# Layer-0 attention: maxima rows placed by two DMAs a phase instead of eight, their split moved to GpSimd, a lag of 39 steps

### What does this kernel compute?

```python
x = L0_attn_x                                   # 1 x 1024 x 256
xn = _layernorm(x)
# layer-0 attention: 16 heads of 16, RoPE on Q and K, causal
scores = einsum('bhqd,bhkd->bhqk', Q, K) / sqrt(16)
probs = softmax(where(causal, scores, -inf))
s = (probs @ V) @ Wo.T + bo
x = x + s * silu(ffn0(xn))
...
# layer 1: grouped-query attention and a mixture of experts, the same pattern
```

### What does the change do?

The head index of the partial maxima is permuted so that even heads come first, and the parts are ordered by side (even or odd heads), part, head. `qz` gets the shape [half, pair, 512] behind the partitions, so one DMA fills two neighbouring rows of one side for two pairs of heads. The split of the negated maxima moves from the vector queue to the gpsimd queue, in four operations instead of two. LAG goes from 37 to 39.

```diff
-            return (qz if b < 2 else kz)[:, 4 * (b % 2):4 * (b % 2) + 4, tok(t)]
+            at = slice(4 * (b % 2), 4 * (b % 2) + 4)
+            return qz[:, t * P // HALF, at, t * P % HALF:t * P % HALF + P] if b < 2 else kz[:, at, tok(t)]
...
-    LAG = 37
+    LAG = 39
...
-        neg_parts = s.sb("a0_neg_parts", [P, 2, 2 * HG * QBLOCKS], F32R)
+        neg_parts = s.sb("a0_neg_parts", [P, 2, 2, 2, HG // 2 * QBLOCKS], F32R)
...
+        def by_side(hh):
+            return hh % 2 * HG // 2 + hh // 2
...
-                    for hh in range(HG):
-                        pair, rows = where(p, hh)
-                        for n in range(2):
-                            at = n * HG * QBLOCKS + hh * QBLOCKS
-                            row = rows.start + 3 * DH0 + n
-                            sp.dma_start(f32(qz[row:row + 1, pair, c * HALF:c * HALF + HALF]),
-                                         m_rows[at:at + QBLOCKS, p % 2, :]).then_inc(m_placed[p % 2], 16)
+                    for side in range(2):
+                        row = 64 * side + 3 * DH0
+                        sp.dma_start(f32(qz[row:row + 2, c, HG // 2 * g:HG // 2 * (g + 1), :]),
+                                     m_rows[HG * QBLOCKS * side:HG * QBLOCKS * (side + 1), p % 2, :])\
+                            .then_inc(m_placed[p % 2], 16)
...
-                        pe.wait_ge(m_placed[p % 2], 16 * 2 * HG * (p // 2 + 1))
+                        pe.wait_ge(m_placed[p % 2], 16 * 2 * (p // 2 + 1))
...
-                    pe.wait_ge(neg_lo_done, p + 1)
+                    pe.wait_ge(neg_lo_done, 2 * p + 2)
...
+                def negated(p):
+                    side = [by_slot(neg[:, p % 2, HG // 2 * QBLOCKS * n:HG // 2 * QBLOCKS * (n + 1)]) for n in range(2)]
+                    hi, lo = ([in_order(neg_parts[:, p % 2, n, part, :]) for n in range(2)] for part in range(2))
+                    pool.wait_ge(neg_done, p + 1)
+                    if p >= 2:
+                        pool.wait_ge(m_ready, p - 1)
+                    for n in range(2):
+                        pool.tensor_copy(hi[n], side[n]).then_inc(neg_hi_done, 1)
+                    for n in range(2):
+                        pool.wait_ge(neg_hi_done, 2 * p + n + 1)
+                        pool.tensor_tensor(lo[n], side[n], f32(hi[n]), ALU.subtract).then_inc(neg_lo_done, 1)
+                for p in range(NP):
+                    negated(p)
...
-                        if step == end:
-                            dve.wait_ge(neg_done, p + 1)
-                            if p >= 2:
-                                dve.wait_ge(m_ready, p - 1)
-                            dve.tensor_copy(in_order(neg_parts[:, p % 2, 0:HG * QBLOCKS]), by_slot(neg[:, p % 2, :])).then_inc(neg_hi_done, 1)
-                        if step == end + 1:
-                            dve.wait_ge(neg_hi_done, p + 1)
-                            dve.tensor_tensor(in_order(neg_parts[:, p % 2, HG * QBLOCKS:]), by_slot(neg[:, p % 2, :]),
-                                              in_order(f32(neg_parts[:, p % 2, 0:HG * QBLOCKS])), ALU.subtract)\
-                               .then_inc(neg_lo_done, 1)
```

More of the change, by code:

```diff
@@ L480, in _ @@
                     sp.wait_ge(m_done, p + 1)
-                    for hh in range(HG):
-                        pair, rows = where(p, hh)
-                        for n in range(2):
-                            at = n * HG * QBLOCKS + hh * QBLOCKS
-                            row = rows.start + 3 * DH0 + n
-                            sp.dma_start(f32(qz[row:row + 1, pair, c * HALF:c * HALF + HALF]),
-                                         m_rows[at:at + QBLOCKS, p % 2, :]).then_inc(m_placed[p % 2], 16)
+                    for side in range(2):
[3 more added lines that the diff above has]
+                            .then_inc(m_placed[p % 2], 16)
                 for n in range(2):
-                    sp.wait_ge(m_placed[n], 16 * 2 * HG * NP // 2)
+                    sp.wait_ge(m_placed[n], 16 * NP)
             @block.tensor
@@ L509, in pieces @@
                         diag = (i + 1) * P == k + w
-                        last = pe.matmul(bank[:, at:at + w], qz[rows, pair, i * P:i * P + P], kz[rows, pair, k:k + w],
+                        last = pe.matmul(bank[:, at:at + w], qz[rows, i // QBLOCKS, pair, i % QBLOCKS * P:i % QBLOCKS * P + P], kz[rows, pair, k:k + w],
                                          start=True, stop=not diag)
@@ L527, in scores @@
                     if n == FIRST[p]:
-                        pe.wait_ge(m_placed[p % 2], 16 * 2 * HG * (p // 2 + 1))
+                        pe.wait_ge(m_placed[p % 2], 16 * 2 * (p // 2 + 1))
                     bank, at = bank_free(("E", n)), 0
                     for j, q, w in EXP_UNITS[PHASES[p][1]][u]:
-                        last = pe.matmul(bank[:, at:at + w], kz[rows, pair, j * P:j * P + P], qz[rows, pair, q:q + w],
+                        last = pe.matmul(bank[:, at:at + w], kz[rows, pair, j * P:j * P + P],
+                                         qz[rows, q // HALF, pair, q % HALF:q % HALF + w],
                                          start=True, stop=q != j * P)
@@ L565, in maxima_transposed @@
                 def maxima_transposed(p):
-                    pe.wait_ge(neg_lo_done, p + 1)
+                    pe.wait_ge(neg_lo_done, 2 * p + 2)
                     bank = bank_free(("m", p))
-                    pe.transpose(bank[0:2 * HG * QBLOCKS, 0:P], f32(neg_parts[:, p % 2, :]), ident[:, :]).then_inc(m_ready, 1)
+                    pe.transpose(bank[0:2 * HG * QBLOCKS, 0:P], f32(neg_parts[:, p % 2, :, :, :]).rearrange("p s n r -> p (s n r)"), ident[:, :]).then_inc(m_ready, 1)
                 def heads_transposed(p):
@@ L609, in _ @@
                             if p >= 2:
-                                act.wait_ge(m_placed[p % 2], 16 * 2 * HG * (p // 2))
+                                act.wait_ge(m_placed[p % 2], 16 * 2 * (p // 2))
                             act.activation(m_rows[:, p % 2, :], bank_of(("m", p))[0:2 * HG * QBLOCKS, 0:P], ACT.Copy)\
@@ L633, in _ @@
                         dve.wait_ge(pieces_ready, step + 1)
-                        dve.tensor_reduce(part[:, c, g % 2, hh, slot:slot + w // P],
+                        dve.tensor_reduce(part[:, c, g % 2, by_side(hh), slot:slot + w // P],
                                           bank_of(("S", step))[:, 0:w].rearrange("p (b x) -> p b x", x=P), AX.X,
@@ L640, in _ @@
                             dve.wait_ge(max_done, end)
+                            if p >= 2:
+                                dve.wait_ge(neg_lo_done, 2 * (p - 1))
                             dve.tensor_reduce(neg[:, p % 2, :], part[:, c, g % 2, :, :]
@@ L1521, in build @@
             diag_mask_t = s0.sb("diag_mask_t", [P, 2, P], BF16)
-            qz = s0.sb("qz", [P, H0 // 2, T], F32R)
+            qz = s0.sb("qz", [P, NC, H0 // 2, HALF], F32R)
             kz = s0.sb("kz", [P, H0 // 2, T], F32R)
```

### Where does the old version spend its time?

The page is one execution under the profiler, slowest core; times in us unless marked ns, Lnnn a source line. Parts: engine busy times, 40 slices in busy tenths (PEclk is TensorE's granted clock), DMA queues, the critical chain, the costliest instruction groups (busy, mean ns, idle before and its releaser), DMA issues. The chain is left out here.

```text
span 436.7 us, 7992 instructions; the slowest of 8 cores (426.4 to 436.7 us)
## 1 busy us (share of the span) xinstructions
PE 366.7 (84%) x2446; PEld 257.9 (59%) x2446; DVE 260.1 (60%) x525; ACT 191.4 (44%) x371; POOL 67.8 (16%) x76
## 2 busy tenths in 40 slices
PE   0387897998997997997876969998788799799997
PEld 0266795664563363553345958887577467456665
DVE  2777927977875776573002585366899724375640
ACT  0335653046663664564764233435423422444430
POOL 2266950000000000000000180100423204000000
PEclk9997996559996898696996889999989899999999
DMA  7700000000000000000003999000000000500000
GB/s 151 184 0 2 2 2 0 4 2 3 4 2 2 4 2 3 2 2 1 4 2 105 319 336 342 34 2 1 0 2 0 0 2 1 182 12 0 2 1 14
DMA packets 6520, 18.88 MB, mean 43 GB/s; under 512 B 1488, under 2 KB 3792, under 8 KB 5712
## 3 DMA queue, kind: packets, MB, share of 16 engines
q1 hardware_dynamic: 6480, 18.37, 13.9%
HBM read 18.11 MB, written 0.13 MB: 42 GB/s over the span
## 5 line engine op out<-in xcount | busy, mean ns | idle before, releaser
L634 DVE TENSOR_REDUCE a_part<-v_raw 128x4 f32<-128x512 f32 (+1 forms) x94 | 57.0, 634 | 15.3 <-PE v_raw L518 10.7
L605 ACT ACTIVATE a_prob<-v_raw 128x512 f32<-128x512 f32 (+1 forms) x87 | 45.3, 554 | 37.9 <-PE v_raw L539 25.2
L634 DVE TENSOR_REDUCE a_part<-a_ring 128x4 f32<-128x512 f32 (+1 forms) x66 | 39.8, 628 | 21.8 <-PE a_ring L518 16.0
L605 ACT ACTIVATE a_prob<-a_ring 128x512 f32<-128x512 f32 (+1 forms) x73 | 38.9, 561 | 31.2 <-PE a_ring L532 17.7
L510 PE MATMUL v_raw<-kz,qz 64*128 64x512 f32 (+3 forms) x114 | 47.8, 488 | 1.0 <-ACT vz L594 1.0
L559 PE MATMUL a_O<-a_prob,vz 128*32 128x512 f32 (+3 forms) x384 | 44.1, 548 | 3.7 <-ACT a_prob L605 3.6
L532 PE MATMUL v_raw<-qz,kz 64*128 64x512 f32 (+3 forms) x103 | 39.6, 456 | 2.6 <-DMA qz<-a_m_rows 2.0
L532 PE MATMUL a_ring<-qz,kz 64*128 64x512 f32 (+3 forms) x89 | 35.1, 469 | 6.3 <-DMA qz<-a_m_rows 5.7
L510 PEld LDWEIGHTS v_raw<-kz,qz 64*128 64x128 f32 x114 | 24.5, 232 | 19.0 <-issue 18.7
L510 PE MATMUL a_ring<-kz,qz 64*128 64x512 f32 (+3 forms) x78 | 33.1, 481 | 0.3 <-PEq L158 0.3
L1614 POOL TENSOR_TENSOR wkv_hi<-x_tok,zero 128x1024 fp32r<-128x1024 f32 x2 | 4.2, 2114 | 182.4 <-DMA x_tok<-in_wkv 182.4
(11 more groups left out here) (232 smaller groups left out, 979.3 us busy)
## 6 DMA issues: line engine op xcount, KB each, us to landing
wf<-in_wf SPq DMA_DIRECT2D x6, 384.0 KB, 6.6
wq<-in_wq SPq DMA_DIRECT2D x1, 2048.0 KB, 28.7
a_wo<-in_wo SPq DMA_DIRECT2D x1, 2048.0 KB, 9.8
wd<-in_wd SPq DMA_DIRECT2D x1, 1792.0 KB, 25.7
wg<-in_wg SPq DMA_DIRECT2D x1, 1760.0 KB, 16.9
wu<-in_wu SPq DMA_DIRECT2D x1, 1760.0 KB, 21.2
first<-in_x_tok SPq DMA_DIRECT2D x4, 256.0 KB, 5.5
qz<-a_m_rows SPq DMA_DIRECT2D x64, 2.0 KB
```

What stands on the lines that cost most here:

```text
L605: act.activation(prob[:, n // HG % RING, hh, 0:w], bank_of(("E", n))[:, 0:w], ACT.Exp).then_inc(exp_done, 1)
L634: dve.tensor_reduce(part[:, c, g % 2, hh, slot:slot + w // P], bank_of(("S", step))[:, 0:w].rearrange("p (b x) -> p b x", x=P), AX.X, ALU. ...
```

### How fast was the old version?

| | |
|---|---|
| time, median of 3 runs | 436.98 us (435.72 to 438.26) |
| profiled execution, its own time | 438.34 us |
| its span (slowest core) | 436.7 us; other cores 426.4 to 436.3 |
| PE / DVE / ACT / POOL busy | 366.7 / 260.1 / 191.4 / 67.8 us |
| mean granted TensorE clock, core 0 | 0.902 |
| layer-0 attention in the trace | from about 67 to about 235 us |

### What was predicted before the run?

The prediction took the matmul engine to bound the stage from about 67 to 235 us; 437.0 - 7.7 (waits) - 0.3 (vector work) + 0.8 (longer lag) = 429.8, predicted as 430.0 us, range 426.5 to 434.5.

### Faster or slower?

Change in run time: -3.6%.

The changed kernel takes 421.06 us (median of 4 runs, 419.77 to 423.58) beside 437.12 us: ratio 0.9641, 95% interval 0.9584 to 0.9698, a gain of 16.1 us where 7.0 was forecast. The profiled execution took 420.19 us; its cores span 414.3 to 418.6 us, before 426.4 to 436.7.

A forecast was written before the change was run, and what follows sets the result against it.

The forecast's parts named there:

- the matmul engine bounds this stage: From about 67 to 235 us the matmul engine sets the pace; vector and scalar engines have spare time after 37 steps.
- four of eight phases wait for the DMAs: In four phases the matmul engine stands still until the maxima rows land in the query operand, together 7.7 us.
- all 7.7 us would go: Earlier DMA issue and two more lag steps give 5.5 us of relief, removing nearly all 7.7 us of waits.
- 3.7 forecast: Two DMA issues take about 1.2 us instead of 4.88, so a phase's last row leaves 3.7 us sooner.
- The sum: Whole-kernel arithmetic: 437.0 less 7.7 for waits, less 0.3 for vector work, plus 0.8 for the lag: 429.8 us.
- move either way: The granted clock may rise or fall once the matmul engine's pauses are gone; no amount entered the sum.
- the term: The gain from removing the matmul engine's waits for the maxima rows, entered as 7.7 us.
- The strongest counter-case: Denser middle 112 us granted a clock lower by 0.1, costing about 12 us, to 441 us; chance of slower 0.04.
- The split on GpSimd: Four small operations on gpsimd take about as long as the vector split, which ended 1.35 us after the reduce.
- was to wait seldom: In the maxima phases the transpose should seldom wait for the split on gpsimd; no separate time given.
- The 0.3 us that the sum took off: Vector engine spared two 0.17 us operations, counting only in the first 37 steps, for the one split there.
- The longer lag: Lag 39 allows two steps more, 1.8 us in the middle, but costs 0.8 us at the two ends.

### Why was the prediction wrong: on the slowest cores each long pause cost its own length and then about 10 us at half clock?

**The main cause.** The kernel went from 437.1 to 421.1 us because TensorE no longer stands still for the DMAs that place the maxima rows. Before, it stood still four times on core 0, 7.7 us together, and each of the three long pauses (2.5, 2.4 and 2.0 us) came together with a drop of its granted clock to 0.50 (1.2 of 2.4 GHz) for about 10 us. The change removed both. Filling the three pauses with matmuls whose results are thrown away, with the DMAs as late as before, gave 428.2 us (its ratio to the kernel before, 0.9795, times 437.1): 9.0 us (interval 6.9 to 11.0) are the clock's. The 7 us from there to 421.1 are left for the waits themselves; this part is a subtraction. The attention stage alone gives the same order: its median over the eight cores is 166.3 us before, 156.3 with the pauses filled and 150.9 with the change. Placing the rows by two DMAs alone, with the old lag and the split on the vector engine, gave the whole gain (ratio 0.9633, interval 0.9602 to 0.9664; the full change 0.9641).

**What was right.** That the matmul engine bounds this stage, that four of eight phases wait for the DMAs, and that all 7.7 us would go: no such wait is left. Two DMA issues take 1.26 us where eight took 4.88, so the last leaves 3.6 us sooner (3.7 forecast); that alone exceeds the longest wait, 2.5 us.

**The step that failed.** The sum charged a pause with its own length and let the clock "move either way", with no amount. The trace showed the loss, though not what it costs: over 120 to 145, 166 to 190 and 190 to 215 us, each with a long pause, core 0's mean clock was 0.79 to 0.80; between 145 and 166 us, with none, it was 1.00. Behind a pause a matmul of 512 columns showed 0.76 us, and 0.39 ten microseconds later. With the 9 us that the filled pauses measured, the term should have been 7.7 plus about 9, which gives 437.0 - 7.7 - 9 - 0.3 + 0.8 = 420.8 us. The Trainium skill describes a like case on the page "TensorE: Matmul & The Clock Gate", section "HAM oscillation — how this bites in real kernels": there each wait for a DMA, of about 3 to 5 us, throttles the array again, so that the work behind it starts at the low clock. The trace shows the same behind shorter waits, of 2.0 to 2.5 us: 0.76 us against 0.39.

The cores of the kernel before said so too, in one execution. Core 3 and core 1 had the same waits for the DMAs between 120 and 215 us, 6.8 us each, but core 3 was granted 0.96 there and core 1 0.84; core 3's stage took 159.3 us and core 1's 167.2. Core 3's waits (us in total, times, longest) and two of its windows (stretch and length in us, busy us and instructions of PE, PEld, DVE, ACT and POOL, granted clock, DMA share, GB/s):

```profile
PE a_ring L532 <- DMA qz<-a_m_rows: 4.9, 2, 2.5
...
PE v_raw L532 <- DMA qz<-a_m_rows: 1.9, 1, 1.9
```

```profile
166.00:190.00 24.00, 20.39 (x208) 11.33 (x200) 16.06 (x31) 13.75 (x27) 0.00 (x0) 0.93 0.01 2
190.00:215.00 25.00, 19.34 (x211) 9.87 (x206) 5.00 (x13) 17.49 (x38) 0.00 (x0) 1.00 0.01 3
```

Behind its pauses core 3 lost less (0.93, and 0.93 from 120 to 145 us) or nothing (1.00). The time is that of the slowest core, and on the four slowest (0, 4, 1 and 6) all three of these windows had 0.79 or 0.80.

**The strongest counter-case pointed the wrong way.** It had the denser stretch granted a lower clock, for 441 us. The denser stretch was granted more: core 0's mean from 120 to 145 us rose from 0.80 to 1.00 while TensorE's busy time there went from 21.2 to 24.1 us.

**The split on GpSimd.** It was forecast to take as long as on the vector engine; it ends 0.82 us after the reduce instead of 1.35. On core 0 the transpose, which was to wait seldom, waits for it twice, 2.3 us together; before it waited once for the vector engine, 2.1 us. The split decides nothing: of two kernels with the two DMAs and the old lag, the one with it on GpSimd has a median stage of 150.2 us and the one with it on the vector engine 150.8, too close to tell apart. The 0.3 us that the sum took off for the vector engine's spared work is too small to be seen in that difference.

**The longer lag.** It was priced at 0.8 us for two more steps at both ends. With lag 37 the changed kernel has the ratio 0.9653 (interval 0.9569 to 0.9736), so at this size its price cannot be told apart from nothing. The lag alone, in the kernel before, shortens the waits to 2.3 us and gives 426.1 us; beside the two DMAs it adds no gain.

**What stays open.** Behind about 186 us, where the maxima scores have run out, some cores lose the clock in the changed kernel too, where no wait for a DMA is left: from 186 to 204 us cores 2 and 6 have 0.72 and core 0 1.00, and core 0's window from 190 to 215 us has 0.82. So the waits for the DMAs are not the only thing behind which the clock falls. What decides it from core to core was not tried, nor why equal pauses cost core 3 less than core 1. The part of the kernel behind the stage is also about 2 us shorter (medians 201.75 and 199.7); it begins at a lower clock before than after on core 0, as its first two windows show, before and then after, but no run isolates that:

```profile
234.30:240.00 5.70, 4.74 (x21) 4.38 (x22) 2.48 (x4) 4.06 (x6) 0.00 (x0) 0.50 0.60 189
240.00:246.00 6.00, 6.00 (x40) 6.00 (x40) 3.68 (x5) 0.98 (x2) 0.00 (x0) 0.72 1.00 314
```

```profile
219.60:225.00 5.40, 4.34 (x23) 4.08 (x24) 2.26 (x4) 3.38 (x6) 0.00 (x0) 0.70 0.64 150
225.00:231.00 6.00, 6.00 (x49) 5.83 (x48) 4.62 (x7) 1.66 (x2) 0.00 (x0) 1.00 0.99 326
```

### What carries over to other kernels?

Where TensorE sets the pace, read the granted clock in windows behind each of its longer waits before pricing the wait: here three waits of 2.0 to 2.5 us cost about as much again, 9.0 us, through the clock. Small DMAs that are issued one after another on one queue cost their issue time in series (0.6 us each here), so put what a consumer waits for together in few of them. If a wait cannot be shortened, matmuls that nobody reads can keep the clock up: here they gave 9.0 (6.9 to 11.0) of the 16.1 us.

### What did the hardware show that was not expected?

The same pause does not cost every core the same: in one execution of the kernel before, with equal waits, the stage took 159.3 us on core 3 and 167.2 us on core 1, beside a mean clock of 0.96 and 0.84 from 120 to 215 us. With the lag alone lengthened, core 0 and core 2 had a wait of about 1 us at the same place, and only core 2 lost the clock (1.00 and 0.69 from 186 to 204 us), which goes with 5.3 us of its stage. An issue of a DMA of 8 KB took as long as one of 2 KB, about 0.6 us (1.26 us for two, 4.88 us for eight).
